# A fused two-layer kernel: long TensorE calls in halves, weight preparation in parts, the skip projection apart, front statistics on ScalarE and GpSimd, and another order on each engine

## What was changed

TensorE's calls for the input, gate, output and q/k projections and for the convolution each become two calls of half the products, placed apart in the order. The squares of the second layer's weights, their sums and `demodulate` are done in 5, 5 and 8 calls where they were one each. `project_wu(i)` becomes `project_u(i)`, the skip, which needs only v, and `project_w(i)`, which needs the attention's output. The mean of the front layer norm becomes a 49th column of the B/C/dt projection, the mean square a ScalarE call, and variance, root and bias are GpSimd calls; VectorE's `bn_stats` for the front is gone. All engines have another order, some elementwise calls change between VectorE and GpSimd, `BANKS` is another table, and fewer filler products are issued. The maximum before the softmax is a minimum of negated scores. The tuples `EXP_BY_HEAD`, `CONV_ELSEWHERE`, `STYLE_BY_TWO`, `SKIP_BY_TWO`, `GATE_BY_TWO` and `VALUES_BY_TWO` are empty, so the functions that belong to them (`take_taps`, `add_taps`, `take_in`, `take_y`, `take_ydT`, `take_v` and so on) are never called.

```diff
-        gWxT = sb("gWxT", [P, MC, NPROJ])
+        gWxT = sb("gWxT", [P, MC, NPROJ + 1])
...
+            def convolve(n, h):
+                if h == 0:
+                    pe.wait_ge(s["dg"], MC)
+                    pe.wait_ge(s["xr"], n + 1)
+                    claim("cv", n)
...
+                for m in (2 * h, 2 * h + 1):
...
+            def sum_squares(w):
...
+                pe.wait_ge(s["w_sq"], 2 + w)
...
-                    mm = pe.matmul(ps[:, 0:NPROJ], xc[:, m, :], gWxT[:, m, :], start=(m == 0),
+                    mm = pe.matmul(ps[:, 0:NPROJ + 1], xc[:, m, :], gWxT[:, m, :], start=(m == 0),
...
-            def project_wu(i):
+            def project_u(i):
+                pe.wait_ge(s["vs"], TPC * (i // 4 + 1))
+                ps = claim("fin", i)
...
+            def project_w(i):
                 pe.wait_ge(s["oT"], i + 1)
+                ps = product("fin", i)
...
-            project_in(0); project_in(1); fold_dt(); convolve(0); fold_norm(); project_in(2); transpose_xc(0)
-            project_bc(0); convolve(1); sum_squares(); transpose_xc(1); project_bc(1); turn_bc(0)
-            project_gate(0); keep_busy(0, 10); weights(0, 0); weights(0, 1); keep_busy(0, 1); spread(0, 0)
-            keep_busy(0, 6); spread(0, 1); keep_busy(0, 6); spread(0, 2); turn_bc(1); convolve(2); spread(0, 3)
...
+            project_in(0, 0); project_in(0, 1); fold_dt(); project_in(1, 0); convolve(0, 0); convolve(0, 1)
+            project_in(1, 1); fold_norm(); transpose_xc(0); project_bc(0); convolve(1, 0); convolve(1, 1)
+            sum_squares(0); sum_squares(1); project_bc(1); transpose_xc(1); keep_busy(0, 2); sum_squares(2)
+            keep_busy(0, 1); sum_squares(3); sum_squares(4); keep_busy(0, 3); project_gate(0, 0); turn_bc(0)
+            project_gate(0, 1); project_in(2, 0); project_in(2, 1); keep_busy(0, 1); project_in(3, 0)
+            project_in(3, 1); weights(0, 0); spread(0, 0); weights(0, 1); project_gate(1, 0); spread(0, 1)
+            keep_busy(0, 2); turn_bc(1); spread(0, 2); convolve(2, 0); spread(0, 3); keep_busy(0, 1)
...
-            transpose_p(7, 0); weigh_v(6); transpose_p(7, 1); project_wu(5); transpose_o(6); weigh_v(7)
-            project_wu(6); transpose_o(7); project_wu(7)
+            transpose_p(6, 1); project_u(6); weigh_v(6); transpose_p(7, 0); transpose_p(7, 1); project_w(5)
+            transpose_o(6); weigh_v(7); project_w(6); transpose_o(7); project_u(7); project_w(7)
...
+            def take_mean(n):
+                act.wait_ge(s["proj"], n + 1)
...
+                act.activation(mean[:, :], product("proj", n)[:, NPROJ:NPROJ + 1], ACT.Copy, scale=-1.0)\
+                    .then_inc(s["mean"], 1)
+            def mean_square(n):
+                act.wait_ge(s["xcT"], n + 1)
...
+                act.activation(z[:, :], product("xcT", n)[:, :], ACT.Square, scale=DI ** -0.5, accum_out=square[:, :])\
+                    .then_inc(s["sq_a"], 1)
...
+            def stats_front(n):
...
+                pool.tensor_scalar(mean2[:, :], mean[:, :], mean[:, :], -1e-5, ALU.mult, ALU.add).then_inc(s["m2_a"], 1)
...
+                pool.tensor_tensor(veA[:, :], square[:, :], mean2[:, :], ALU.subtract).then_inc(s["ve_a"], 1)
...
                 pool.tensor_tensor(rsA[:, n % 2:n % 2 + 1], veA[:, :], half_pow[:, 0:1], ALU.pow).then_inc(s["rs_a"], 1)
...
+                pool.tensor_tensor(nbA[:, n % 2:n % 2 + 1], mean[:, :], rsA[:, n % 2:n % 2 + 1], ALU.mult)\
+                    .then_inc(s["nb_a"], 1)
...
-            def stats_front(n):
-                dve.wait_ge(s["xcT"], n + 1)
-                mean_var(n, "a", product("xcT", n), DI, bnA[:, :], mvA[:, :], veA[:, :], 1e-5)
...
-            memory_parts(); memory(); constants(); widen_folds(); add_style(0); add_style(1); fold_gain()
-            add_style(2); stats_front(0); bias_front(0); base_bc(0); take_bc(0); shift(dve, 0); skip(dve, 0)
-            first_rest(dve, 0); scale_b(0); stats_front(1); demodulate(); decays(0); bias_front(1); base_bc(1)
-            take_bc(1); skip(dve, 1); scan(0, 0); scale_b(1); scan(0, 1); scan(0, 2); third_part(dve, 1)
...
+            memory(); add_style(0); fold_gain(); constants(); widen_folds(); add_style(1); memory_parts()
+            gain(dve, 0); shift(dve, 0); skip(dve, 0); first_rest(dve, 0); base_bc(0); take_bc(0); scale_b(0)
+            third_part(dve, 0); gain(dve, 1); shift(dve, 1); base_bc(1); demodulate(0); demodulate(1)
+            skip(dve, 1); demodulate(2); decays(0); demodulate(3); take_bc(1); add_style(2); add_style(3)
+            demodulate(4); first_rest(dve, 1); scale_b(1); scan(0, 0); scan(0, 1); scan(0, 2); scan(0, 3)
...
```

More of the change, by code:

```diff
@@ L33 @@
 NPROJ = 3 * DS
+EXP_BY_HEAD = ()
+CONV_ELSEWHERE = ()
+STYLE_BY_TWO = ()
+SKIP_BY_TWO = ()
+GATE_BY_TWO = ()
+VALUES_BY_TWO = ()
 CLIP = 10.0
@@ L218, in build, with freed @@
                  "fold": (("w_folde", 0, 1),), "dsum": (("w_dsume", 0, 1),), "dt": (("w_dte", 0, 1),)}
+        def freed(kind, n):
+            if kind in ("sc0", "sc1"):
+                j = int(kind[-1])
+                return ((f"e{j}", n + 1) if (n, j) in EXP_BY_HEAD else (f"sub{j}", subtracted(n, j) + 1),)
+            for k, tiles, name in (("in", STYLE_BY_TWO, "xi"), ("ydT", GATE_BY_TWO, "yt"), ("v", VALUES_BY_TWO, "vi")):
+                if kind == k and n in tiles:
+                    return ((name, tiles.index(n) + 1),)
+            return tuple((name, per * n + first) for name, per, first in FREED[kind])
         def product(kind, n):
@@ L238, in of_pair, with subtracted, convolved @@
             return x_all[:, :, r, :].rearrange("p c (t b) -> p c b t", b=SPC)[:, :, b:b + 2, :]
+        def subtracted(i, j):
+            return sum((k, j) not in EXP_BY_HEAD for k in range(i))
+        def convolved(e, n):
+            elsewhere = sum(k <= n for k in CONV_ELSEWHERE)
+            if elsewhere:
+                e.wait_ge(s["tap"], elsewhere)
+            if n + 1 - elsewhere:
+                e.wait_ge(s["conv"], n + 1 - elsewhere)
         def chain_rows(j, k=ROWS):
@@ L392, in claim @@
                 if holder[b]:
-                    for name, per, first in FREED[holder[b][0]]:
-                        pe.wait_ge(s[name], per * holder[b][1] + first)
+                    for name, count in freed(*holder[b]):
+                        pe.wait_ge(s[name], count)
                 holder[b] = (kind, n)
@@ L420, in fold_norm, with project_in @@
                 mm.then_inc(s["w_fold"], 1)
[L422 to L437, removed]
+            def sum_squares(w):
+                if w == 0:
+                    pe.wait_ge(s["w_sq"], 1)
+                    claim("dsum", 0)
+                pe.wait_ge(s["w_sq"], 2 + w)
+                ps = product("dsum", 0)
+                for c in range(KC):
+                    for k in range(KC):
+                        mm = pe.matmul(ps[:, (w * KC + c) * SEQ:(w * KC + c + 1) * SEQ],
+                                       sq_l1[:, w, k, c * P:(c + 1) * P], sq_cond[:, (0 if w < 3 else KC) + k, :],
+                                       start=(k == 0), stop=(k == KC - 1))
+                if w == 4:
+                    mm.then_inc(s["w_dsum"], 1)
+            def project_in(n, h):
+                if h == 0:
+                    pe.wait_ge(s[f"ld_x{min(n, 2) if n < TPC else 3}"], 16 * KC)
+                    pe.wait_ge(s["ld_win"], 16)
+                    claim("in", n)
+                ps = product("in", n)
+                for m in (2 * h, 2 * h + 1):
                     for k in range(KC):
@@ L440, in project_in @@
                                        start=(k == 0), stop=(k == KC - 1))
[L441 to L447, removed]
+                if h == 1:
+                    mm.then_inc(s["in_proj"], 1)
+            def convolve(n, h):
+                if h == 0:
+                    pe.wait_ge(s["dg"], MC)
+                    pe.wait_ge(s["xr"], n + 1)
+                    claim("cv", n)
+                ps = product("cv", n)
                 t0 = n % TPC * T
-                for m in range(MC):
+                for m in (2 * h, 2 * h + 1):
                     for k in range(TAPS):
@@ L513, in read_out, with project_gate @@
                 mm.then_inc(s["read"], 1)
[L515 to L519, removed]
+            def project_gate(n, h):
+                if h == 0:
+                    pe.wait_ge(s[f"ld_x{min(n, 2) if n < TPC else 3}"], 16 * KC)
+                    pe.wait_ge(s["ld_gate"], 16)
+                    claim("gate", n)
+                ps = product("gate", n)
+                for m in (2 * h, 2 * h + 1):
                     for k in range(KC):
@@ L530, in transpose_y, with project_out @@
                 mm.then_inc(s["ydT"], 1)
[L532 to L541, removed]
+            def project_out(n, h):
+                if h == 0:
+                    pe.wait_ge(s["ld_out"], 16)
+                    pe.wait_ge(s["ygT"], n + 1)
+                    claim("out", n)
```

(92 more changed lines are left out.)

497 lines of the change are left out of this document (297 added, 200 removed), and 26 rows, old and new, of the table BANKS.

## The computation

```python
def L0(x, t_emb, ...):                       # x (128, 64, 256), d_inner 512, d_state 16
    xr, gate = split(x @ W_in.T, 2)
    xr = xr + t_emb[:, None, :]
    xc = silu(depthwise_conv4(xr) + b_conv)
    xn = (xc - xc.mean(-1)) / sqrt(xc.var(-1) + 1e-5) * ln_g + ln_b
    Bm, Cm, dt = split(xn @ W_xproj.T, 3)
    dt = tanh(dt @ W_dt.T + b_dt) * 0.01
    Ad = 1.0 + dt * -tanh(A_log)
    Bd = Bm * minimum(norm(xn), 1.0)
    # for every token in turn:
    #   h = clip(h * ad + bd * xt, -10, 10);  y_t = ct . h
    y = ys + D * xn
    return y * silu(gate) @ W_out.T

def L1(x, ..., styles):                      # 16 heads of 16
    x = x * s1;  x = (x - mean) * rsqrt(var + 1e-5)
    q, k, v = (x @ w.T * dcoef(w, s1) for w in (wq, wk, wv));  v = v * s2
    out  = softmax(q k^T * scale) v @ w_weight.T * w_dc
    skip = v @ u_weight.T * u_dc
    return out + skip

x = x + L0(x, cond);  x = x + L1(x, ..., cond)
```

## Where the time went without the edit

| | before |
|---|---|
| median of 3 runs (lowest to highest) | 281.39 us (280.8 to 282.74) |
| the profiled execution: its own time, its span | 280.06 us, 277.8 us |
| spans of the eight cores | 271.1 to 277.8 us |
| PE busy, PEld busy | 257.1 us (93%), 193.0 us |
| DVE, ACT, POOL busy | 200.8, 111.6, 106.7 us |

### One profiled run, no edit

How to read it: one execution, slowest core, us unless ns; L and a number is a source line. 1 busy time by engine, 2 the same in 40 slices (tenths; PEclk the granted TensorE clock), 3 DMA queues, 4 the chain that set the end, 5 groups by cost and what they waited for, 6 DMA issues and landing times. The chain is left out here.

```text
span 277.8 us, 6465 instructions; the slowest of 8 cores (271.1 to 277.8 us)
## 1 busy us (share of the span) xinstructions
PE 257.1 (93%) x2275; PEld 193.0 (69%) x2275; DVE 200.8 (72%) x373; ACT 111.6 (40%) x263; POOL 106.7 (38%) x159
## 2 busy tenths in 40 slices
PE   0899996899999999999999999999999899959992
PEld 0899982774883885786687587387558649836892
DVE  5214354699899896796889878799888983494743
ACT  1745564233324234144223334363861124254820
POOL 4002338436644655717442644777000122050021
PEclk9999669999999999999999999999999999995999
DMA  5695270351612601601610270017000010000011
GB/s 109 164 291 151 59 110 20 87 73 38 112 23 58 107 9 47 117 12 28 116 32 2 65 107 1 21 39 115 3 0 2 1 41 21 0 19 2 2 30 47
DMA packets 18575, 15.85 MB, mean 57 GB/s; under 512 B 5984, under 2 KB 17376, under 8 KB 18416
## 3 DMA queue, kind: packets, MB, share of 16 engines
q1 hardware_dynamic: 18544, 15.44, 26.6%
HBM read 11.24 MB, written 4.19 MB: 56 GB/s over the span
## 5 line engine op out<-in xcount | busy, mean ns | idle before, releaser
L1149 DVE CUSTOM_DVE_ANT_0 g<-ps_u,g,hi 128x512 f32<-128x512 f32 x126 | 101.7, 807 | 21.7 <-PE ps_u L500 15.8
L511 PE MATMUL ps_y<-g,cms 128*32 128x512 f32 x256 | 31.2, 599 | 0.0
L451 PE MATMUL ps<-xr,diag 128*128 128x128 f32 x256 | 30.7, 278 | 0.0
L451 PEld LDWEIGHTS ps<-xr,diag 128*128 128x128 f32 x256 | 29.2, 192 | 1.2 <-issue 1.1
L500 PE MATMUL ps_u<-xs,Wb 64*128 64x512 bf16 x128 | 25.7, 386 | 0.9 <-DVE g L1149 0.7
L439 PE MATMUL ps<-x_all,WinT 128*128 128x128 f32 x112 | 16.1, 306 | 7.8 <-DMA WinT<-WinT_dram 7.8
L439 PEld LDWEIGHTS ps<-x_all,WinT 128*128 128x128 f32 x112 | 15.1, 218 | 8.6 <-issue 8.6
L913 POOL TENSOR_TENSOR rsA<-veA,half_pow 128x1 f32<-128x1 f32 x8 | 4.4, 549 | 42.0 <-DVE veA L1077 42.0
L521 PEld LDWEIGHTS ps<-x_all,WinT 128*128 128x128 f32 x128 | 16.3, 207 | 2.2 <-issue 2.2
L521 PE MATMUL ps<-x_all,WinT 128*128 128x128 f32 x128 | 17.8, 297 | 0.0
L500 PEld LDWEIGHTS ps_u<-xs,Wb 64*128 64x128 bf16 x128 | 6.5, 92 | 15.0 <-issue 9.3
(11 more groups left out here) (193 smaller groups left out, 505.0 us busy)
## 6 DMA issues: line engine op xcount, KB each, us to landing
xn_parts<-parts SPq DMA_DIRECT2D x24, 128.0 KB, 2.3
xs<-xn_parts SPq DMA_DIRECT2D x16, 192.0 KB
xs<-xn_parts SPq DMA_DIRECT2D x16, 128.0 KB
L1T<-L1T_dram SPq DMA_DIRECT2D x1, 1280.0 KB, 12.8
WinT<-WinT_dram SPq DMA_DIRECT2D x2, 512.0 KB, 9.8
xs<-xn_parts SPq DMA_DIRECT2D x16, 64.0 KB
out_dram<-room SPq DMA_DIRECT2D x8, 128.0 KB, 2.2
WoutT<-WoutT_dram SPq DMA_DIRECT2D x1, 512.0 KB, 14.7
```

The lines of the kernel that those rows point to most:

```text
L451: mm = pe.matmul(ps[:, m * P:(m + 1) * P], diag[:, m, k, :], xr[:, m, t0 + k:t0 + k + T, :].rearrange("p t s -> p (t s)"), start=(k == 0), ...
L511: mm = pe.matmul(ps_y[32 * w:32 * w + 32, :], cms[:, n % 2, w, 32 * u:32 * u + 32], g[:, 4 * w + u, :], start=(u == 0), stop=(u == 3))
L1149: dve._custom_dve(bass.dve_ops.TENSOR_ADD_SAT, out=g[:, t % RING, :], in0=ps_u[step % UB][:, :], in1=before, s0=hi[:, at], s1=lo[:, at]).t ...
```

## Forecast, written ahead of the run

TensorE was taken to bound the kernel, VectorE as second limit. Savings of 3.5 (fillers), 1 (statistics), 3 (start) and 1.5 us (tail) sum to 9.0 us, from 281.4 to 272.4 us, range 265 to 282.5.

## Timing with the edit

The kernel now needs 4.3% less time.

The changed kernel takes 269.42 us (median of 4 runs, 268.24 to 271.09) against 281.69 us before on the same chip (280.8 to 282.74). The ratio is 0.957, with a 95% interval of 0.949 to 0.964: 12.3 us or 4.3% faster.

What follows compares the result with a forecast made beforehand.

Steps and rivals of the forecast that it cites:

- The tail: End of the kernel: a pair's eight skip products leave the chain behind oT; 1.5 us for the last pairs together.
- Fillers of tiles 1 to 7: Scan tiles 1 to 7: one of 20 filler products is left, worth 5.2 us, counted as 3.5 us for waits.
- the danger of a falling clock: Start: 31 fillers before the end of tile 0 cut to 11, TensorE idles and its clock falls to the lower level.
- Front statistics off VectorE: Front statistics leave VectorE, freeing 8 times 0.69 us; counted as 1 us, since VectorE is not the first limit.
- The start: Before the first scan step: VectorE's waits of 6.58 and 5.31 us are reordered away; 3 us counted.
- the rival: Start: clock falls and statistics through ScalarE and four GpSimd calls delay the scan: 286 us; slower by over 1%: 0.14.

## Review

### Why the prediction was right, and which of its steps were not

The forecast was 272.4 us, 9 us faster, and the kernel took 269.4 us against 281.7 us, 12.3 us faster (ratio 0.957, 0.949 to 0.964). Direction and range held; the terms of the sum did not, one by one. They missed in both directions, and the largest piece of the scan stage's gain is in none of them, so it is partly luck that the total came within 3 us.

The main cause that a run shows is the skip product of the second layer, made apart from the output product: put back beside it, it took the kernel from 269.42 to 276.25 us, 6.8 of the 12.3 us. Cut at the first and the last scan step (medians of eight cores), the start is 1.2 us longer, the scan stage 8.0 us shorter (178.9 to 170.9) and the tail 5.2 us shorter (50.9 to 45.7). The other large piece is 4.3 us in the scan steps of the first tile, which the traces locate and no run takes apart.

*The tail: 1.5 us were forecast, 5.2 came.* The step was right in mechanism and mis-sized. It counted that the eight skip products of a pair of sequences leave the chain behind oT, the attention's transposed output, and booked most of them as hidden. With the skip product put back beside the output product, and all else as changed, the tail was 50.4 us instead of 45.7 us: 4.7 us of the tail hang on this move alone, and 1.6 us of the scan stage too (172.5 against 170.9 us), where the skips of the first three pairs stand. The 4.7 us are 3.2 us of TensorE's idle time, which the skip products now fill, and 1.5 us of work, mostly one pair's skip that is now done inside the scan stage. Here a product with early inputs was worth more as filling for waits than for its own length on the chain.

*Fillers of tiles 1 to 7: 3.5 us were forecast, 0.5 to 1.6 came.* The step took TensorE's busy share, 29.75 of 30 us, as proof that work taken out of it shows in the time. Taking the same 20 fillers out of the kernel before left it at 281.75 against 281.8 us and its scan stage at 178.4 against 178.9 us; 19 of them put back into the changed kernel made its scan stage 1.6 us longer. Most of them stood in waits. The Trainium skill, page "Perfetto Trace Analysis", section "Identifying the Most-Contended Engine", says that the share of time in which the matmul row is busy is not a good measure of how close TensorE is to roofline, the most that the engine could do. Nor does it say here what work taken out gives back: 2.2 us of busy time went with the fillers of the old kernel and 1.7 us of idle time came.

*The first tile's scan steps: not in the sum, 4.3 us came.* The sum counted the fillers of tiles 1 to 7 and left those of tile 0 to the danger of a falling clock. But 20 of those 31 stood between the scan steps of tile 0, and 4 are left. These 16 steps took 20.7 us before and 16.4 us after (20.1 and 15.8 us on cores at full clock). Before, TensorE was busy for all of the 20.1 us on one of them, 4.8 us of it with fillers and 2.05 us with the input projection of tile 3, which is now made ahead of the first scan step; VectorE waited there for products, 1.89 us of it behind one whole convolution. After, its scan steps follow each other without such a wait. Both kernels without and with the fillers of tiles 1 to 7 leave tile 0 as it was, so they say nothing of these. That they and the moved projection are the cause is not shown: with the same few fillers, but the halves glued together, tile 0 took 21.2 us again, though in part from dips of the clock, so the places can count as well.

*Front statistics off VectorE: 1 us was forecast, 2.6 came.* With them back on VectorE and all else as changed, the scan stage was 173.5 us and the kernel took 272.26 us. VectorE was 6.4 us busier on core 0, and 2.6 us showed in the stage. It is nearer to being a limit than the step allowed: the scan is a serial chain of steps on it.

*The order and the halves: not in the sum.* Taken back one at a time, the statistics cost the scan stage 2.6 us, the skip 1.6 us and the fillers of tiles 1 to 7 up to 1.6 us; if these add up, some 2 us of the 8.0 us remain, less than tile 0 alone gained, so the pieces overlap. Two runs bear on the halves. Glued together in the changed order, they made the scan stage 185.6 us and the kernel 285.37 us, slower than before the change; VectorE waited 24.7 us for scan products instead of 14.1 us on one core. The splitting alone, in the kernel before, lengthened the stage to 181.2 us and the kernel to 283.76 against 280.79 us. So the changed order needs the halves, and halves are no gain of their own. Which places of the order carry the rest stays open.

*The start: 3 us less were forecast, 1.2 us more came.* This step failed. It took the two longest waits of VectorE there, 6.58 and 5.31 us, and credited their removal. They did go, but they were not what set the first scan step. In the trace of the kernel before, on its slowest core, the transposed xc of tile 0 was ready only at 22.5 us, and its statistics, behind the wait of 6.58 us, began at 22.68 us. The first scan product was begun at 45.35 us and took 0.39 us, and the first scan step, behind the wait of 5.31 us, came at 46.12 us. So each wait held the chain up by half a us at most. The chain from the transposed xc of tile 0 to the first scan weights is 20.6 us in the changed kernel at full clock, and 19.9 us on core 1 of the kernel before in spite of a mild dip. What became longer in it can be read off VectorE: the call that takes tile 0's B, C and dt from the projection comes 3.2 us after the transposed xc before (21.87 us, core 2) and 9.6 us after it in the changed kernel (22.12 us, core 2), as the gain, the shift and the first parts of tile 0 now stand ahead of it:

```profile
25.10 0.27 DVE L1114 SCALAR_TENSOR_TENSOR bc<-ps,rsA,base 128x48 f32<-128x48 f32 x1
```

```profile
31.73 0.27 DVE L1347 SCALAR_TENSOR_TENSOR bc<-ps_u,rsA,base 128x48 f32<-128x48 f32 x1
```

Most of that is made up again further on, and no run puts this order back. Some 0.7 of the 1.2 us lie ahead of the chain: TensorE's first product waits for the load of its weights, which landed at 7.9 us in the median after and at 7.1 us before. With the first calls of TensorE put back in the old order the first scan step stayed at 46.6 us against 46.7 us in the one execution there is, but there the weights landed at 9.3 us; counted from the landing it came after 37.7 us against 39.0 us, so these calls can be part of the loss.

*The danger that was named, a falling clock at the start, is there.* Three of the eight cores of the changed kernel show 5 to 8 tenths of the clock in the slices between 26 and 46 us; on core 3 it is 0.50 from 30 to 38 us, the lower level of 1.2 GHz. On these three the chain of 20.6 us took 25.4 to 26.2 us, and their first scan steps come at 48.2 to 49.7 us. But the kernel before had dips there on every core (a mean of 0.74 from 20 to 40 us on the slowest), and its chain took 19.9 to 22.4 us with them, so the danger did not turn the result. The rest of the rival, statistics through ScalarE and GpSimd that delay the scan, does not show: with the statistics back on VectorE the first scan step came at 48.0 us, no earlier. In the tail it went the other way: four cores of the kernel before had a dip, with tails of 51.6 to 52.7 us against 50.0 us without, and after no core's tail exceeds 45.7 us.

### What to carry to other kernels

A unit that is busy for 98% of the time is not shown to be the limit: take one piece of its work out, alone, and look. Split a product by when its inputs are ready, and use the early part to fill the waits of the late one; that gave the largest gain that a run shows here, 4.7 us in the tail and 6.8 us for the kernel. Splitting long calls in front of a serial chain pays only in an order made for it: the same halves glued in the new order cost 14.7 us of the scan stage, and split in the old order 2.3 us. And compare stage by stage, tile by tile: over half of the scan stage's gain was in one tile of eight.

### What the runs showed of the hardware that was not expected

TensorE's first products come at half rate while the clock column says 1.00. Windows of 2 us on core 0 of the changed kernel, from 13 to 21 us:

```profile
13.00:15.00 2.00, 2.00 (x11) 2.00 (x11) 0.85 (x4) 0.75 (x1) 0.00 (x0) 1.00 1.24 205
15.00:17.00 2.00, 2.00 (x11) 2.00 (x10) 0.00 (x0) 0.00 (x0) 0.00 (x0) 1.00 0.91 348
17.00:19.00 2.00, 2.00 (x17) 2.00 (x16) 0.00 (x0) 0.00 (x0) 0.00 (x0) 1.00 0.96 339
19.00:21.00 2.00, 2.00 (x21) 2.00 (x20) 0.60 (x1) 1.14 (x4) 0.00 (x0) 1.00 0.84 171
```

11 matmuls in 2 us become 21; TensorE had then worked without a gap since 6.44 us on this core. On core 0 of the kernel before, which began at 7.69 us, it was 12 from 11 to 13 us and 18 from 13 to 15 us. The Trainium skill, page "TensorE: Matmul & The Clock Gate", section "What's actually happening", says of the clock gate that "the default state is throttled, and activity releases the throttle". The rates agree with that; the clock column does not show it. On five of the eight cores of the changed kernel the first convolution still took 4.45 to 5.75 us; in the kernel before, and in the changed kernel with the old first calls, it took 3.84 us on every core. Those two have 32 input matmuls in front of it, the changed kernel 24.

Cores of one execution differ in their dips and in when the first weights land (6.1 to 10.0 us in the changed kernel): their first scan steps come from 43.3 to 49.7 us, with the same program.

In halves, with other products between them, the 192 convolution matmuls of the scan stage took 24.4 us in the changed kernel (24.6 us in the split kernel before), and whole 22.8 to 23.0 us, by the groups of TensorE in the stage's window.
